# First attention stage: context normalisation, one half of the key squares and query scaling moved from VectorE to GpSimd

## The chip, the cores and the metric

The kernel runs on one core of a Trainium2 chip. A core has five engines with their own instruction streams: TensorE (PE in the profile, its weight loads PEld), VectorE (DVE), ScalarE (ACT), GpSimd (POOL) and SyncE (SP, which here issues DMAs). They meet through semaphores. The metric is the device time of one execution in microseconds (us); the lower, the better.

## What is computed

The reference is a network of four stages on x of shape (64, 64, 128), each added to x through a gate: cross-attention with a context, a soft mixture of experts, a second cross-attention, a routed mixture of experts. The change lies in the first stage alone, cut here to what matters:

```python
x = x + tanh(g_xattn[0]) * xattn(ctx_1024, layernorm(x), mask, ...)

xn = layernorm(ctx, ln_x_g, ln_x_b)         # the context
ln = layernorm(layernorm(x), ln_l_g, ln_l_b)
q  = ln @ W_q
kv = concatenate([xn @ W_kv, ln @ W_kv], axis=1)
q, k, v = heads(q), heads(k), heads(v)      # 2 heads of 64
qn = q / max(norm(q) / sqrt(64), 1e-8) * q_gamma * 64 ** -0.5
kn = k / max(norm(k) / sqrt(64), 1e-8) * k_gamma
out = softmax(mask(qn @ kn.T)) @ v @ W_out + b_out
```

Everything is float32 (some TensorE operands are split into a high and a low part).

## The kernel before

The stage (`stage_attention0`) works through the 64 batches in 8 octets of 8 batches. Two batches of 64 tokens fill the 128 partitions, so an octet has four token tiles 128x128 for x (`x_hat`) and four for the context (`ctx_hat`), and eight key tiles.

Each engine runs its own `body(o)` for o = -1 to 7, written out in full by `walk`. A body has two parts: the head of octet h = o + 1 (normalise, transpose, project to queries, keys and values, squares, root-mean-square scaling, transpose again) and the core of octet o (similarity, softmax, product with the values, output projection). So octet o's softmax and the next octet's projections are interleaved, in an order fixed by hand on each engine. `need(engine, semaphore, n)` is a wait; on an engine everything behind a wait stays behind it.

- **VectorE** in `body(o)`: `x_hat` (L825, four tensor_scalars) and `ctx_hat` (L830, four more), each token tile less its mean, times its inverse deviation; `finish(o - 1)` (the residual, L805, and its statistics); the softmax's maximum, subtraction, row sum and reciprocal; then three squares (L889) with their sums over 64 (L891), for the first half of the keys, the queries and the second half of the keys; the clamp of the root (L894) and its reciprocal (L896); `kn` (L898) and `qn` (L902), keys and queries times that reciprocal. The squares are written to the buffers of `kn` and `qn`.
- **GpSimd** in `body(o)`: probabilities times the reciprocal row sum (L739, two instructions); x plus the gated output bias (L745, read by `finish(o)`); and, as work for the next stage, the low parts of two expert weight tiles (L749, two instructions). Ahead of `body(-1)` it has a preamble: constants, `gated_b_out` (L723), the mask (L726), `slot_gb` (L729), each behind the DMA of its data.
- **ScalarE** copies the projected keys and values out of PSUM in two halves (L965, L979) and the queries (L969), takes the exponentials (L958) and the root of the sums (L989), and writes `kT` (L1005) and `qT` (L1009).
- **TensorE** in `body(o)`: first the transposes of the four `ctx_hat` (L1037) and the four `x_hat` (L1039) of octet o + 1; then the similarity of octet o (L1051 for the mask, L1054); the projections (L1061, L1064, L1069); transposes of the probabilities (L1077), their product with the values (L1084), the output projection (L1093); transposes of `kn` (L1099) and `qn` (L1104). The order at the top of its body is:

```python
need(pe, s["x_hat"], h + 1)
need(pe, s["ctx_hat"], h + 1)
need(pe, s["kT_ready"], h)
for p in range(OP):
    pe.transpose(X[:, p, :], ch[:, p, :], c.ident[:])
```

- **SyncE** issues the input DMAs up front; two small loads (L703, L704) wait for the fifth `ctx_hat`.

The stages are separated by a barrier of all engines.

Of the kernel before, what the change touches and what calls it, by code (L numbers as in the profile page):

```python
# [25 lines left out]
D = 128  # L26
# [16 lines left out]
def need(eng, sem, count):  # L43

    if isinstance(count, int) and count <= 0:
        return
    eng.wait_ge(sem, count)
# [12 lines left out]
def has_core(o):  # L60
    return not (isinstance(o, int) and o < 0)


def has_head(o):
    return not (isinstance(o, int) and o >= OCTETS - 1)
# [541 lines left out]
def stage_attention0(c):  # L607
# [3 lines left out]
    with ExitStack() as ctx:  # L611
# [45 lines left out]
        names = ("wq_loaded cols_loaded mask_loaded ctx_bn ctx_aggr inv_a inv_b inv_done bias_a "  # L657
                 "mask_ready gam_ready gbout_ready zeroed ones_ready x_hat ctx_hat tx kv_in kv_proj kv_copied q_proj "
                 "q_copied squared sum_sq root root_max root_inv kn qn kt qt kT_ready qT_ready sim neg_max shifted "
                 "exped row_sum row_inv probs_normed pt probsT av oT_ready out_proj x_biased x_new bn aggr "  # L660
                 "slots_loaded vecs_loaded slot_bn slot_aggr slot_gb slot_hat slot_tx slot_T slot_hi slot_lo "
                 "w_loaded w_hi wd_loaded gates_loaded gates_ready ident_zeroed ident_ready x_bn "
                 "kept first_aggr first_root first_hat first_scaled first_normed first_tx first_hi norm_loaded")
# [43 lines left out]
        @block.gpsimd  # L707
        def _(pool):
            pool.memset(c.ident[:], 0.0).then_inc(s["ident_zeroed"], 1)
            pool.wait_ge(s["ident_zeroed"], 1)  # L710
            pool.affine_select(out=c.ident[:], in_=c.ident[:], compare_op=ALU.not_equal, fill=1.0, base=0,
                               pattern=[[-1, P]], channel_multiplier=1).then_inc(s["ident_ready"], 1)
            pool.memset(ones[:].bitcast(F32), 0.0).then_inc(s["ones_ready"], 1)
            pool.memset(bias[:].bitcast(F32), 0.0).then_inc(s["ones_ready"], 1)
            pool.wait_ge(s["ones_ready"], 2)
            pool.memset(ones[0:1, :].bitcast(F32), 1.0).then_inc(s["ones_ready"], 1)
            for i in range(2):

                pool.memset(qT[i][:], 0.0).then_inc(s["zeroed"], 1)
            pool.wait_ge(s["cols_loaded"], 16 * 9)  # L720
            pool.tensor_scalar(gam[:, 0:1], gam_raw[:], float(DH) ** -0.5, None, ALU.mult).then_inc(s["gam_ready"], 1)
            pool.wait_ge(s["gates_ready"], 1)
            pool.tensor_scalar(gbout[:], bout[:], c.gates[:, 0:1], None, ALU.mult).then_inc(s["gbout_ready"], 1)  # L723

            pool.wait_ge(s["mask_loaded"], 16)
            pool.tensor_scalar(bias[0:1, :], mask_raw[:], -MASKED, MASKED, ALU.mult, ALU.add  # L726
                               ).then_inc(s["mask_ready"], 1)
            pool.wait_ge(s["vecs_loaded"], 48)
            pool.tensor_scalar(slot_gb[:], slot_cols[:, 0:2], slot_cols[:, 2:3], None, ALU.mult  # L729
                               ).then_inc(s["slot_gb"], 1)  # L730
            pool.wait_ge(s["gbout_ready"], 1)

            def body(o, par):
                if has_core(o):

                    for g in range(2):
                        need(pool, s["row_inv"], 2 * o + g + 1)
                        r = half_of(g)
                        pool.tensor_tensor(pr[:, r, :], pr[:, r, :], over(rs[:, r], P, 2), ALU.mult  # L739
                                           ).then_inc(s["probs_normed"], 1)  # L740
                if has_core(o):

                    need(pool, s["x_hat"], o + 1)
                    xo = c.x[:, bass.ds(4 * o, OP), :]
                    pool.tensor_tensor(xo, xo, over(gbout[:], OP, 1), ALU.add).then_inc(s["x_biased"], 1)  # L745
                    for n, (raw, (hi, lo)) in enumerate(((w0.gate_raw, w0.gate), (w0.up_raw, w0.up))):
                        need(pool, s["w_hi"], 2 * o + n + 1)
                        r = bass.ds(2 * o, 2)
                        pool.tensor_tensor(lo[:, r, :], raw[:, r, :], hi[:, r, :].bitcast(F32), ALU.subtract)  # L749

                if o == OCTETS - 1:
                    pool.wait_ge(s["norm_loaded"], 32)
                    pool.wait_ge(s["first_hat"], 1)
                    pool.tensor_tensor(ready.xn[:], xh[:], over(ready.ng[:], OP, 1), ALU.mult).then_inc(s["first_scaled"], 1)
                    pool.wait_ge(s["first_scaled"], 1)
                    pool.tensor_tensor(ready.xn[:], ready.xn[:], over(ready.nb[:], OP, 1), ALU.add
                                       ).then_inc(s["first_normed"], 1)

            walk(pool, body)

        @block.vector
        def _(dve):
# [46 lines left out]
            def body(o, par):  # L809
# [10 lines left out]
                if has_head(o):  # L820

                    need(dve, s["tx"], h)
                    for p in range(OP):
                        t = 4 * h + p
                        last = dve.tensor_scalar(xh[:, p, :], c.x[:, t, :], c.stats[:, t, 0:1], c.inv[:, bass.ds(t, 1)],  # L825
                                                 ALU.subtract, ALU.mult)
                    last.then_inc(s["x_hat"], 1)
                    for p in range(OP):
                        t = 4 * h + p
                        last = dve.tensor_scalar(ch[:, p, :], ctx_sb[:, t, :], cstats[:, t, 0:1], cinv[:, bass.ds(t, 1)],  # L830
                                                 ALU.subtract, ALU.mult)
                    last.then_inc(s["ctx_hat"], 1)
                if isinstance(o, int) and o == 0:
                    dve.wait_ge(s["slot_hi"], 1)
                    dve.tensor_tensor(w0.slotsT[1][:], se_T, w0.slotsT[0][:].bitcast(F32), ALU.subtract
# [39 lines left out]
                if has_head(o):  # L875


                    k = kv[1 - par][:, :, 0:D]
                    parts = [(k[:, half_of(0), :], sq_k[:, half_of(0), :], slice(0, 8)), (q[:], sq_q[:], slice(16, 24)),
                             (k[:, half_of(1), :], sq_k[:, half_of(1), :], slice(8, 16))]  # L880
                    for n, (src, square, r) in enumerate(parts):
                        if n == 1:
                            need(dve, s["q_copied"], h + 1)
                        else:
                            need(dve, s["kv_copied"], 2 * h + 1 + n // 2)
                        need(dve, s["sum_sq"], 3 * h)
                        need(dve, s["kt"], h)
                        need(dve, s["qt"], h)
                        dve.tensor_tensor(square, src, src, ALU.mult).then_inc(s["squared"], 1)  # L889
                        need(dve, s["squared"], 3 * h + n + 1)  # L890
                        dve.tensor_reduce(ss[:, r], square.rearrange("p b (h d) -> p b h d", h=HEADS), AX.X, ALU.add  # L891
                                          ).then_inc(s["sum_sq"], 1)
                    need(dve, s["root"], h + 1)
                    dve.tensor_scalar(root[:], root[:], RMS_EPS, None, ALU.max).then_inc(s["root_max"], 1)  # L894
                    need(dve, s["root_max"], h + 1)
                    dve.reciprocal(root[:], root[:]).then_inc(s["root_inv"], 1)  # L896
                    need(dve, s["root_inv"], h + 1)
                    dve.tensor_tensor(kn[:].rearrange("p b (h d) -> p b h d", h=HEADS),  # L898
                                      kv[1 - par][:, :, 0:D].rearrange("p b (h d) -> p b h d", h=HEADS),
                                      over(root[:, 0:16].rearrange("p (b h) -> p b h", h=HEADS), DH, 3), ALU.mult  # L900
                                      ).then_inc(s["kn"], 1)
                    dve.tensor_tensor(qn[:].rearrange("p b (h d) -> p (b h) d", h=HEADS),  # L902
                                      q[:].rearrange("p b (h d) -> p (b h) d", h=HEADS),
                                      over(root[:, 16:24], DH, 2), ALU.mult).then_inc(s["qn"], 1)
                if o == OCTETS - 3:
                    dve.wait_ge(s["kept"], 1)
                    for t in range(OP):
# [13 lines left out]
        def _(act):  # L921
# [13 lines left out]
            def body(o, par):  # L935
# [23 lines left out]
                if has_head(o):  # L959

                    need(act, s["kv_proj"], 2 * h + 1)
                    need(act, s["squared"], 3 * (h - 1))
                    need(act, s["kn"], h - 1)
                    need(act, s["av"], h - 1)
                    act.copy(kv[1 - par][:, 0:OB // 2, :], K[:]).then_inc(s["kv_copied"], 1)  # L965
                    need(act, s["q_proj"], h + 1)
                    need(act, s["qn"], h)
                    need(act, s["squared"], 3 * h)
                    act.copy(q[:], X[:, 0:OP, :]).then_inc(s["q_copied"], 1)  # L969
                if has_core(o):  # L970

# [1444 lines left out]
```

## Time and profile before

| | |
|---|---|
| Median of 3 runs | 1566.03 us (1564.68 to 1566.2) |
| Profiled execution | 1569.37 us, span 1567.6 us |
| Busy share of the span: TensorE, VectorE, ScalarE, GpSimd | 90%, 70%, 61%, 34% |
| First attention stage | 0 to 192 us of the span |
| Mean granted clock of TensorE over the span | 0.976 |

The profile is one execution. Times in its rows are microseconds from the span's start, unless they are marked ns. A row of a timeline has the start, the duration (of all instructions of the row together, from the first's start to the last's end), the engine, the line, the operation, the tile written and the tiles read, the shape, the count, and in brackets the idle time of the engine before it with what ended that. A granted clock of 1.00 is TensorE's full speed of 2.4 GHz, 0.50 is 1.2 GHz; one between them is a mean over the stretch.

### The profile page before, as it was taken

How to read it: one execution, taken by the hardware profiler on the slowest of the kernel's cores; microseconds unless marked ns; L12 is line 12 of the kernel's file. 1: busy time of each engine (PE TensorE's matmuls, PEld its weight loads, DVE VectorE, ACT ScalarE, POOL GpSimd, SP SyncE). 2: the span in 40 equal slices, each digit the busy share in tenths (PEclk: the TensorE clock that was granted, in tenths of full speed). 3: DMA queues.
4: the chain of work that ended last, by engine and by line, in shares of the span. 5: the costliest groups of instructions: out<-in, count | busy, mean ns of one | idle time of the engine just before them, and what ended most of it. 6: DMA issues, size and time to landing. Idle time of an engine off the chain costs nothing. (4 is left out here: it accounts for less than half of the span.)

```text
span 1567.6 us, 33228 instructions
## 1 busy us (share of the span) xinstructions
PE 1407.7 (90%) x11869; PEld 1172.0 (75%) x11869; DVE 1104.8 (70%) x2588; ACT 958.3 (61%) x1531; POOL 539.1 (34%) x517
## 2 busy tenths in 40 slices
PE   2777579989999999999999999997899999978995
PEld 1666458878888888888888888886777777766874
DVE  7798576666676766766766666654679999975555
ACT  2778457657666666666666766663566666535552
POOL 2333332232232322322321421311233444445764
PEclk9999799999999999999999999998999999999998
DMA  8100010079980000000000000004000000003336
GB/s 239 52 4 1 5 51 2 1 125 187 39 114 1 1 1 2 1 2 1 2 1 1 2 1 2 1 1 123 1 28 5 15 15 15 18 28 81 91 88 190
DMA packets 124850, 60.43 MB, mean 39 GB/s; under 512 B 41817, under 2 KB 120113, under 8 KB 124562
## 3 DMA queue, kind: packets, MB, share of 16 engines
q1 hardware_dynamic: 120146, 48.92, 16.9%
q0 software_dynamic: 4544, 9.38, 1.8%
q8 instruction: 100, 1.64, 0.4%
q14 instruction: 60, 0.49, 0.1%
HBM read 28.84 MB, written 29.44 MB: 37 GB/s over the span
## 5 line engine op out<-in xcount | busy, mean ns | idle before, releaser
L1410 ACT ACTIVATE gelu<-psG,b_cols 128x512 f32<-128x512 f32 x256 | 176.3, 689 | 174.3 <-PE psG L141 153.7
L1510 PE MATMUL psDown<-w_down,hidden 128*64 128x128 f32 x4096 | 252.0, 276 | 0.6 <-DVE expert_out L1295 0.6
L1289 DVE SCALAR_TENSOR_TENSOR hidden<-psU,b_cols,gelu 128x512 f32<-128x512 f32 x256 | 188.9, 746 | 77.6 <-ACT gelu L1410 52.7
L1510 PEld LDWEIGHTS psDown<-w_down,hidden 128*64 128x64 f32 x4096 | 220.9, 137 | 18.4 <-DVE expert_out L1295 9.0
L1295 DVE TENSOR_TENSOR expert_out<-psDown,b_down 128x512 f32<-128x512 f32 x128 | 88.0, 687 | 148.7 <-PE psDown L1510 148.4
L1242 POOL TENSOR_TENSOR combine_sum<-combine_sum,combineT 128x512 f32<-128x512 f32 x48 | 61.5, 1281 | 346.7 <-ACT combineT L1424 346.7
L1271 POOL TENSOR_TENSOR dispatchT<-dispatchT,dispatch_inv 128x512 f32<-128x512 f32 x64 | 67.7, 1058 | 231.3 <-DVE dispatch_inv L1390 231.3
L1766 POOL TENSOR_TENSOR probs<-probs,row_sum 128x512 f32<-128x512 f32 x64 | 66.4, 1037 | 167.7 <-DVE row_sum L1866 167.5
L139 PE MATMUL psU<-slots_hi,w_up_hi 128*128 128x512 f32 x256 | 103.0, 402 | 10.8 <-DVE hidden L1289 10.7
L139 PE MATMUL psG<-slots_hi,w_gate_hi 128*128 128x512 f32 x256 | 103.3, 403 | 1.8 <-ACT max_c_row L1465 0.7
L141 PE MATMUL psG<-slots_hi,w_gate_lo 128*128 128x512 f32 x256 | 100.4, 392 | 0.0
L141 PE MATMUL psU<-slots_hi,w_up_lo 128*128 128x512 f32 x256 | 100.3, 392 | 0.0
L140 PE MATMUL psU<-slots_lo,w_up_hi 128*128 128x512 f32 x256 | 100.2, 391 | 0.0
L140 PE MATMUL psG<-slots_lo,w_gate_hi 128*128 128x512 f32 x256 | 100.1, 391 | 0.0
L2168 POOL DMA_INDIRECT expert_y<-tile_y,tile_to x78 | 75.2, 965 | 46.7 <-issue 20.3
L1912 ACT ACTIVATE probs<-probs 128x512 f32<-128x512 f32 x64 | 40.5, 632 | 78.7 <-DVE probs L1860 78.0
L1231 POOL TENSOR_TENSOR combineT<-logits,max_c_row 128x512 f32<-128x512 f32 x64 | 83.6, 1312 | 1.5 <-ACT max_c_row L1465 1.5
L1372 DVE TENSOR_TENSOR slots_lo<-psM,slots_hi 128x512 fp32r<-128x512 f32 x128 | 81.9, 681 | 0.3 <-ACT slots_hi L1453 0.3
L1467 ACT ACT_TABLE_LOAD x63 | 80.8, 1283 | 1.1
L1441 ACT ACT_TABLE_LOAD x62 | 79.5, 1283 | 1.1
L1557 PEld LDWEIGHTS psM<-dispatch,x_normed 64*128 64x128 f32 x1024 | 62.1, 187 | 23.6 <-issue 23.6
L2019 PE MATMUL psO<-B,yT 128*128 128x128 f32 x512 | 66.5, 285 | 14.7 <-ACT yT L1924 14.7
(392 smaller groups left out, 3514.6 us busy)
## 6 DMA issues: line engine op xcount, KB each, us to landing
sorted_x<-empty_rows SPq DMA_DIRECT2D x1, 12736.0 KB, 73.4
tile_rows<-sorted_x SPq DMA_DIRECT2D x78, 65.0 KB, 1.9
sorted_x<-empty_rows SPq DMA_DIRECT2D x1, 4544.0 KB, 28.1
ctx<-in_ctx SPq DMA_DIRECT2D x8, 512.0 KB, 7.1
expert_ys<-expert_y SPq DMA_DIRECT2D x16, 256.0 KB, 5.4
x<-in_x SPq DMA_DIRECT2D x4, 512.0 KB, 6.4
w_gate_raw<-in_L_ffn_Wg SPq DMA_DIRECT2D x1, 2048.0 KB, 10.7
w_up_raw<-in_L_ffn_Wu SPq DMA_DIRECT2D x1, 2048.0 KB, 16.2
```

Of the source, the lines that this page charges most:

```text
L139: pe.matmul(out, stationary[0], moving[0], start=start, stop=False, **more)
L140: pe.matmul(out, stationary[0], moving[1], start=False, stop=False, **more)
L141: return pe.matmul(out, stationary[1], moving[0], start=False, stop=stop, **more)
L1231: pool.tensor_tensor(ct[ch % 4][:].rearrange("p t n -> p (t n)"), raw[:, ch, :], mb[:], ALU.subtract).then_inc(s["ct_sub"], 1)
L1289: dve.scalar_tensor_tensor(hid[e][:, half, :], U[half][:], bcol[:, 1, 4 * ch + 2 * e + half:][:, 0:1], gel[half][:], ALU.add, ALU.mult).th ...
L1295: dve.tensor_tensor(eo[g][:], DN[:], over(bd[:, ch, :], OP, 1), ALU.add).then_inc(s["eo_ready"], 1)
L1372: dve.tensor_tensor(lo, M[:, b, :].rearrange("p (t e n) -> p e t n", t=OP, e=2), hi.bitcast(F32), ALU.subtract).then_inc(s["sl_lo"], 1)
L1410: act.activation(gel[half][:], G[half][:], ACT.Gelu, bias=bcol[:, 0, 4 * ch + 2 * e + half:][:, 0:1]).then_inc(s["gelu"], 1)
L1441: act.activation(eb[(ch + 1) % 2][:], eb[(ch + 1) % 2][:], ACT.Exp).then_inc(s["eb_exp"], 1)
L1467: act.activation(warm[:], ones[:], ACT.Gelu)
L1510: last = pe.matmul(DN[e * SEQ:(e + 1) * SEQ, j, :], hid[e][:, half, b * SEQ:(b + 1) * SEQ], wd[:, 2 * ch + e, half, :], start=(half == 0 a ...
L2168: pool.indirect_dma_start(R.groups[TILES[n][0]].ys, bass.IndirectOffsetOnAxis(ap=to[q % SPARE][:, j:j + 1], axis=0), y[q % SPARE][:, j, :] ...
```

## The change

Three operations of the head move from VectorE to GpSimd: the context normalisation `ctx_hat`, the square of the second half of the keys, and the scaling of the queries `qn`. In GpSimd's `body(o)` the new order is: `ctx_hat` of octet h, the two products of the probabilities, the square, `qn`, and then what came before: the bias addition (L745) and the two low parts (L749). `ctx_hat` waits for the transposes of the octet before and for the inverse deviations; the square for the second copy of the keys and values; `qn` for the reciprocal of the root. VectorE keeps the sum over the moved square, and waits for it through a new semaphore, `squared_late`; the counts in ScalarE's waits follow, as VectorE now counts two squares per octet.

```diff
@@ GpSimd, body(o)
+                h = o + 1
+                if has_head(o):
+                    need(pool, s["tx"], h)
+                    need(pool, s["inv_done"], 2 if h < OCTETS // 2 else 4)
+                    for p in range(OP):
+                        t = 4 * h + p
+                        last = pool.tensor_scalar(ch[:, p, :], ctx_sb[:, t, :], cstats[:, t, 0:1], cinv[:, t:t + 1],
+                                                  ALU.subtract, ALU.mult)
+                    last.then_inc(s["ctx_hat"], 1)
                 if has_core(o):
...
                         pool.tensor_tensor(pr[:, r, :], pr[:, r, :], over(rs[:, r], P, 2), ALU.mult
                                            ).then_inc(s["probs_normed"], 1)
+                if has_head(o):
+                    need(pool, s["kv_copied"], 2 * h + 2)
+                    need(pool, s["sum_sq"], 3 * h)
+                    need(pool, s["kt"], h)
+                    late = kv[1 - par][:, half_of(1), 0:D]
+                    pool.tensor_tensor(sq_k[:, half_of(1), :], late, late, ALU.mult).then_inc(s["squared_late"], 1)
+                    need(pool, s["root_inv"], h + 1)
+                    need(pool, s["sum_sq"], 3 * h + 3)
+                    pool.tensor_tensor(qn[:].rearrange("p b (h d) -> p (b h) d", h=HEADS),
+                                       q[:].rearrange("p b (h d) -> p (b h) d", h=HEADS),
+                                       over(root[:, 16:24], DH, 2), ALU.mult).then_inc(s["qn"], 1)
                 if has_core(o):
@@ VectorE, body(o)
-                    for p in range(OP):
-                        t = 4 * h + p
-                        last = dve.tensor_scalar(ch[:, p, :], ctx_sb[:, t, :], cstats[:, t, 0:1], cinv[:, bass.ds(t, 1)],
-                                                 ALU.subtract, ALU.mult)
-                    last.then_inc(s["ctx_hat"], 1)
...
-                        dve.tensor_tensor(square, src, src, ALU.mult).then_inc(s["squared"], 1)
-                        need(dve, s["squared"], 3 * h + n + 1)
+                        if n == 2:
+                            need(dve, s["squared_late"], h + 1)
+                        else:
+                            dve.tensor_tensor(square, src, src, ALU.mult).then_inc(s["squared"], 1)
+                            need(dve, s["squared"], 2 * h + n + 1)
...
-                    dve.tensor_tensor(qn[:].rearrange("p b (h d) -> p (b h) d", h=HEADS),
-                                      q[:].rearrange("p b (h d) -> p (b h) d", h=HEADS),
-                                      over(root[:, 16:24], DH, 2), ALU.mult).then_inc(s["qn"], 1)
@@ ScalarE, body(o)
-                    need(act, s["squared"], 3 * (h - 1))
+                    need(act, s["squared"], 2 * (h - 1))
+                    need(act, s["squared_late"], h - 1)
...
-                    need(act, s["squared"], 3 * h)
+                    need(act, s["squared"], 2 * h)
```

## Rows read from the trace of the kernel before

**Rows 1.** Windows: stretch, length, busy us (count) of five engines, PEclk, DMA, GB/s.

```profile
60.00:165.00 105.00, 82.32 (x564) 70.97 (x564) 94.25 (x202) 83.61 (x120) 41.93 (x30) 1.00 0.01 2
39.50:44.50 5.00, 4.92 (x23) 4.93 (x24) 2.68 (x10) 2.66 (x4) 0.00 (x0) 0.50 1.06 293
```

**Rows 2.** Waits from 55 to 165 us: total us, times, longest.

```profile
PE psX L1037 <- DVE ctx_hat L830: 7.5, 6, 1.7
```

**Rows 3.** Timeline of one octet, 112 to 131 us: start, us, engine, line, operation.

```profile
112.20 0.30 DVE L896 RECIPROCAL rms<-rms 128x24 f32<-128x24 f32 x1
112.53 1.22 DVE L898 TENSOR_TENSOR kn<-kv,rms 128x1024 f32<-128x1024 f32 x1
...
114.74 0.60 PE L1104 MATMUL psK<-ident,qn 128*128 128x128 f32 x4
...
115.96 1.36 ACT L1009 ACTIVATE qT<-psK,qk_gamma 64x512 f32<-64x512 f32 x2
...
116.51 0.63 PE L1037 MATMUL psX<-ident,ctx_hat 128*128 128x128 f32 x4 [1.17 <-DVE ctx_hat L830]
...
117.42 0.35 PE L1051 MATMUL psS<-mask_bias,ones_row 128*128 128x256 f32 x1
...
117.61 1.05 PE L1054 MATMUL psS<-kT,qT 128*128 128x128 f32 x8
...
125.18 1.02 ACT L979 COPY kv<-psK 128x1024 f32<-128x1024 f32 x1 [0.56 <-PE psK L1069]
...
126.36 1.04 DVE L889 TENSOR_TENSOR kn<-kv 128x512 f32<-128x512 f32 x1
...
126.81 1.72 POOL L749 TENSOR_TENSOR w_gate_lo<-w_gate_raw,w_gate_hi 128x512 fp32r<-128x512 f32 x1
...
127.43 0.69 DVE L891 TENSOR_REDUCE sum_sq<-kn 128x8 f32<-128x512 f32 x1
...
128.48 1.26 POOL L749 TENSOR_TENSOR w_up_lo<-w_up_raw,w_up_hi 128x512 fp32r<-128x512 f32 x1
128.74 0.22 ACT L989 ACTIVATE rms<-sum_sq 128x24 f32<-128x24 f32 x1
129.00 0.78 DVE L894 TENSOR_SCALAR rms<-rms 128x24 f32<-128x24 f32 x1 [0.88 <-ACT rms L989]
...
129.81 0.30 DVE L896 RECIPROCAL rms<-rms 128x24 f32<-128x24 f32 x1
```

**Rows 4.** Timeline of the last octet, 150 to 205 us.

```profile
170.96 1.78 PE L1054 MATMUL psS<-kT,qT 128*128 128x128 f32 x8
...
176.99 2.04 POOL L739 TENSOR_TENSOR probs<-probs,row_sum 128x512 f32<-128x512 f32 x2 [11.51 <-DVE row_sum L874]
...
181.44 1.27 POOL L749 TENSOR_TENSOR w_up_lo<-w_up_raw,w_up_hi 128x512 fp32r<-128x512 f32 x1
```

**Rows 5.** Timeline in the expert stage, 216 to 221.5 us.

```profile
216.92 1.04 POOL L1271 TENSOR_TENSOR dispatchT<-dispatchT,dispatch_inv 128x512 f32<-128x512 f32 x1 [6.50 <-DVE dispatch_inv L1390]
216.97 3.83 DVE L1337 TENSOR_SCALAR x_hat<-x,x_stats,x_inv 128x128 f32<-128x128 f32 x4
...
217.92 2.54 POOL L1231 TENSOR_TENSOR combineT<-logits,max_c_row 128x512 f32<-128x512 f32 x2
```

**Rows 6.** Timeline of the start of the stage, 0 to 62 us.

```profile
23.12 0.62 POOL L723 TENSOR_SCALAR gated_b_out<-b_out,gates 128x128 f32<-128x128 f32 x1
...
23.58 1.12 PE L1037 MATMUL psX<-ident,ctx_hat 128*128 128x128 f32 x4 [23.58 <-DMA w_out<-in_L_xattn_W_out]
23.83 3.60 POOL L726 TENSOR_SCALAR mask_bias<-mask_raw 1x4096 fp32r<-1x4096 uint8 x1
...
28.25 0.30 POOL L729 TENSOR_SCALAR slot_gb<-slot_cols 128x2 f32<-128x2 f32 x1 [0.83 <-DMA slot_cols<-in_L_ffn_scale]
...
37.74 0.18 DVE L894 TENSOR_SCALAR rms<-rms 128x24 f32<-128x24 f32 x1 [0.29 <-ACT rms L989]
...
39.58 1.97 PE L1099 MATMUL psX<-ident,kn 128*128 128x128 f32 x8 [5.03 <-DVE kn L898]
```

More of the change, by code:

```diff
@@ L659, in stage_attention0 @@
                  "q_copied squared sum_sq root root_max root_inv kn qn kt qt kT_ready qT_ready sim neg_max shifted "
-                 "exped row_sum row_inv probs_normed pt probsT av oT_ready out_proj x_biased x_new bn aggr "
+                 "exped row_sum row_inv squared_late probs_normed pt probsT av oT_ready out_proj x_biased x_new bn aggr "
                  "slots_loaded vecs_loaded slot_bn slot_aggr slot_gb slot_hat slot_tx slot_T slot_hi slot_lo "
```

## The prediction

> **What bounds the kernel now.** I read the windows first. Between 60 and 165 us, the six middle octets of the first attention stage, VectorE is busy 94.25 of 105 us (90%), GpSimd 41.93, and the granted clock is 1.00 (2.4 GHz) throughout [rows 1]. So VectorE looks like the engine to relieve, and GpSimd like one with room. But a busy share does not say which wait ends last, so I read the waits of that stretch next: TensorE waits for `ctx_hat` six times, 7.5 us in all [rows 2]. The transposes that open an octet start when the context normalisation ends.
>
> The timeline of one octet [rows 3] gives the loop. I count from T0, the end of the reciprocal of the root (112.20 + 0.30 = 112.50). VectorE does `kn`, `qn`, `x_hat` and `ctx_hat`; TensorE's transposes start at 116.51, T0 + 4.0; the similarity of the octet, behind them on TensorE, starts at 117.42; softmax, projections and squares follow, and the next reciprocal ends at 130.11. The period is 17.6 us: 4.0 from T0 to the transposes, 13.6 from there to the next T0. `kT` and `qT` on ScalarE end at 115.96 + 1.36 = 117.32, just before the similarity starts: a second path of almost the same length. Whatever VectorE gains before the transposes is therefore worth 0.1 us at most.
>
> **The change part by part.** *GpSimd's order is the main edit.* Before, the addition of the gated bias to x (L745) and the two weight remainders (L749) ran while VectorE squared, and were over at 128.48 + 1.26 = 129.74, ahead of T0 [rows 3]. Now `qn` stands in front of them and waits for T0, and the next octet's `ctx_hat` stands behind them. So the chain from T0 to the transposes becomes, all on GpSimd: `qn`, L745, L749, L749, four `ctx_hat`.
>
> - `qn`: the product with a broadcast factor took 2.04 us for two with VectorE idle, 1.02 each [rows 4]. Here VectorE's `kn` (1.22 us, two SBUF inputs) starts at the same moment. The nearest row of such a meeting: L749 started at 126.81 into a square that ran until 126.36 + 1.04 = 127.40, and took 1.72 instead of 1.27 [rows 3, 4]; 0.45 us were lost to 0.59 us of overlap. For 1.16 us of overlap that is 0.9, so `qn` takes 1.9. Ends: 1.02 and 1.22 + 1.02 = 2.24; I take 1.9, as the meeting is of the same kind.
> - L745 and L749 twice: 1.27 each with VectorE quiet [rows 4], 1.25 from start to start. VectorE's four `x_hat` fall beside them. In the expert stage four such instructions, started 0.05 us after a GpSimd operation, needed 3.83 us, until GpSimd's three operations were over, and GpSimd's two products of that stretch took 2.54, not longer than usual [rows 5]. So VectorE is what waits: `x_hat` ends near T0 + 6, still ahead of `ctx_hat`. 3 x 1.25 = 3.75. Ends: 3.75 and 3 x 1.72 = 5.2.
> - `ctx_hat`, four 128x128 tensor_scalars: GpSimd's nearest, a 128x128 with one factor from memory, took 0.62 [rows 6]. Ends: 0.30, what it took for 128x2 [rows 6], and 1.24, if the second operation costs as much again. I take 0.62, the row of the same size; four make 2.5.
>
> Together 0.1 (the hand-over) + 1.9 + 3.75 + 2.5 + 0.1 = 8.3 after T0, against 4.0: **+4.3 per octet**.
>
> On this the Trainium skill speaks against the change from one side and for it from the other. GPSIMD Engine Reference, section 4.1, calls GpSimd about half as fast as VectorE with two inputs, but roughly at line rate with one. The one-input row speaks against the second half of that (0.62 us for 128 elements, where the mask's 4096 took 3.60 [rows 6]); by the page the sum would come out 6 us lower (a rival below). SBUF — State Buffer, "Who interferes with whom", says that the engine that comes second to the shared port is blocked for the whole instruction: the `x_hat` row agrees (3.83 us), the L749 row only mostly (0.45 of 0.59); by the page `qn` would end after `kn`, 0.3 us later, 2 us over six octets.
>
> *What VectorE sheds* (the second keys' square, `qn`, `ctx_hat`) is mostly idle time won. One gain is real: the clamp of the root takes 0.78 us, as it meets L749 on GpSimd and ends with it, 129.78 against 129.74 [rows 3]; with GpSimd idle it took 0.18 [rows 6]. GpSimd now has nothing to do there: **-0.6** in each of seven octets.
>
> *The late square* waits for the copy that ends at 125.18 + 1.02 = 126.20, when GpSimd is done with the probabilities. At 1.27 [rows 4] it ends at 127.5, the reduction (0.69) at 128.2; ScalarE's root starts at 128.74 behind a table load [rows 3]. It is hidden with 0.5 us to spare, and at 1.72 still just so. The cover is ScalarE's; if that got faster, the square would show. ScalarE's own waits for squares are only counted anew, and ask for those of the octet before.
>
> *The first octet.* `ctx_hat` was done on VectorE before the weights came; now it comes after all of GpSimd's preamble, which waits for the slot vectors' DMAs: `slot_gb` runs at 28.25 for 0.30 [rows 6]. Four at 0.62 end at 31.0. TensorE's first transposes started at 23.58, when the weights came [rows 6]. **+7.5 us**, with no work in its place, as the key projections, copies and squares are a chain behind them. Ends, by the price above: +6.2 and +9.9. No later DMA is moved by this: the two on SP that wait for the fifth `ctx_hat` have the rest of the stage to land in.
>
> *The clock.* TensorE's last work before the transposes ends at 114.74 + 0.60, some 2.8 us after T0 [rows 3]; with `ctx_hat` at 8.2 it would stand idle for over 5 us. After an idle time of 5.03 us in this stage it did eight transposes in 1.97 us, and the stretch from 39.5 to 44.5 was granted 0.50 (1.2 GHz) though it was full of work [rows 1, 6]; between 60 and 165 us, where idle gaps are below 2 us, the clock never fell [rows 1, 2]. So I expect the transposes and at least half of the similarity at 1.2 GHz: 1.97 for 2 x 0.63 less overlap, 0.9 more; 1.78 against 1.05 for the first half [rows 3, 4], 0.7 more; and 0.3 for part of the second half. **+1.9 per octet**; ends: 0, and 2.4 with all of the second half.
>
> **The sum.** GpSimd's order can delay `ctx_hat` only where L745 and L749 of the octet before stand in front of it: six octets. 7.5 - 0.6 + 6 x (4.3 - 0.6 + 1.9) = 7.5 - 0.6 + 33.6 = 40.5 us. What follows the stage starts at its barrier and shifts whole. The profiled execution took 1569.37 us, 0.2% over the median of 1566.03; 40.5 on the median makes **1606.5 us**.
>
> **The rivals.**
> - *The clock stays up.* Same delays, but the gap on TensorE does not lower the clock: 40.5 - 11.4 = 29.1, so 1595. For it: gaps of up to 1.7 us never lowered it [rows 2]. Against: the row after 5.03 us [rows 6]. Chance 0.20.
> - *GpSimd pays for two scalars twice*: 1.24 per `ctx_hat`, 4 x 0.62 x 7 = 17.4 more: 1624. No row has this form; the one-operation row speaks for half. 0.13.
> - *GpSimd normalises at the pace of the mask row*: 3.60 us for 4096 is 0.88 ns each, 0.11 for 128, on the 0.30 of the shortest one [rows 6]: 0.41 per `ctx_hat`, 4 x 0.21 x 7 = 5.9 less: 1600.5. Against: the 0.62. 0.07. (The Trainium skill's GPSIMD Engine Reference, section 4.1, is the rule behind this case.)
> - *No change*: the place is the wait of TensorE for `ctx_hat` in the six octets, the point that decides is T0 + 4.0. If GpSimd's four stages before and in it ended by then, the stage would keep the 7.5 us of the first octet and win 7 x 0.6 = 4.2 and 6 x 0.1 = 0.6: +2.7, so 1568.7, inside the 0.2% (3.1 us) that a measurement can tell. Against: even the cheapest rows make 0.1 + 1.02 + 3.75 + 4 x 0.30 = 6.1. For: only GpSimd's idle share. 0.03.
> - My forecast: 0.55. Something else, either way: 0.02.
>
> **How the numbers follow.** The forecast is the likeliest case. The lower end, 1589, takes the clock's rival with cheap `ctx_hat` (1595 - 6); the upper, 1625, takes the dear one. Slower by over 0.2% are all cases but the fourth and half of the rest: 0.95; within 0.2%: 0.03; faster: 0.02.
>
> **What would show it.** In the profile after: the first transposes (L1037) near 31 us, not 23.6; an octet's period near 23 us, not 17.6, or 21 if the clock stays; the waits led by TensorE for `ctx_hat` on GpSimd, some 5 us each; on GpSimd `qn`, L745, L749, L749, `ctx_hat` back to back; `x_hat` stretched to several times its 1.1 us for four; the clamp at 0.18; a granted clock well under 1.00 in the middle octets. The prediction is wrong if `ctx_hat` ends before T0 + 5, if the first octet is not late, or if the stage after takes up the delay.

## The result and the profile after

The changed kernel takes 1611.65 us (median of 8 runs, 1610.03 to 1614.57) against 1566.3 us before: a ratio of 1.029, 95% interval 1.0279 to 1.0301. It is 45 us slower where 40.5 were forecast. The profiled execution took 1612.22 us.

The first view is the windows of the profile after, with the columns of [rows 1]: the stretch that holds the octets.

```profile
50.00:210.00 160.00, 105.20 (x648) 95.20 (x646) 108.24 (x183) 99.49 (x142) 80.73 (x71) 0.87 0.01 2
```

VectorE's share has fallen from 90% [rows 1] to 68%, GpSimd's has risen from 40% to 50%, and the granted clock was 1.00 before and is 0.87 here. But a share also falls when the stretch grows. The same columns from the second T0 to the last, six octets in each kernel, before and after:

```profile
59.60:165.85 106.25, 82.47 (x564) 71.13 (x564) 95.43 (x203) 84.64 (x122) 42.41 (x30) 1.00 0.01 2
66.57:210.10 143.53, 92.91 (x564) 84.66 (x564) 98.77 (x168) 84.69 (x122) 75.74 (x66) 0.86 0.01 2
```

VectorE has 35 instructions fewer and is no less busy (95.43 us, then 98.77): what it gave away came back as longer `x_hat` instructions, 4.75 us for four in the timeline below, where the four that start at 114.28 in the trace before took 1.11. Its share fell because the octets grew. The waits of 60 to 205 us (total, times, longest) name the place. The longest in that view, GpSimd's own wait for the softmax's row sums (55.7 us), is left out: it was there before (63.8 us from 55 to 165 us).

```profile
...
PE psX L1053 <- POOL ctx_hat L740: 35.7, 6, 6.0
DVE neg_max L880 <- PE psS L1070: 31.1, 7, 5.4
...
POOL qn L758 <- DVE rms L914: 12.4, 6, 2.3
```

TensorE's wait for `ctx_hat` was 7.5 us for six [rows 2] and is 35.7; VectorE's wait for the similarity follows from it. One octet in the timeline after, to be laid beside [rows 3] (`qn` is now L758, the bias addition L765, the low parts L769, `ctx_hat` L740, `x_hat` L845):

```profile
135.45 1.04 POOL L755 TENSOR_TENSOR kn<-kv 128x512 f32<-128x512 f32 x1 [1.37 <-ACT kv L995]
...
136.62 0.69 DVE L909 TENSOR_REDUCE sum_sq<-kn 128x8 f32<-128x512 f32 x1 [1.26 <-POOL kn L755]
137.66 0.22 ACT L1005 ACTIVATE rms<-sum_sq 128x24 f32<-128x24 f32 x1
137.92 0.18 DVE L912 TENSOR_SCALAR rms<-rms 128x24 f32<-128x24 f32 x1 [0.61 <-ACT rms L1005]
...
138.13 0.30 DVE L914 RECIPROCAL rms<-rms 128x24 f32<-128x24 f32 x1
138.47 1.22 DVE L916 TENSOR_TENSOR kn<-kv,rms 128x1024 f32<-128x1024 f32 x1
138.51 2.08 POOL L758 TENSOR_TENSOR qn<-q,rms 128x512 f32<-128x512 f32 x1 [2.02 <-DVE rms L914]
...
139.61 4.75 DVE L845 TENSOR_SCALAR x_hat<-x,x_stats,x_inv 128x128 f32<-128x128 f32 x4
...
140.56 1.27 POOL L765 TENSOR_TENSOR x<-x,gated_b_out 128x512 f32<-128x512 f32 x1
...
141.79 1.26 POOL L769 TENSOR_TENSOR w_gate_lo<-w_gate_raw,w_gate_hi 128x512 fp32r<-128x512 f32 x1
...
143.01 1.27 POOL L769 TENSOR_TENSOR w_up_lo<-w_up_raw,w_up_hi 128x512 fp32r<-128x512 f32 x1
144.26 3.37 POOL L740 TENSOR_SCALAR ctx_hat<-ctx,ctx_stats,ctx_inv 128x128 f32<-128x128 f32 x4
...
147.72 1.09 PE L1053 MATMUL psX<-ident,ctx_hat 128*128 128x128 f32 x4 [5.97 <-POOL ctx_hat L740]
...
149.68 1.91 PE L1070 MATMUL psS<-kT,qT 128*128 128x128 f32 x8
...
162.04 0.30 DVE L914 RECIPROCAL rms<-rms 128x24 f32<-128x24 f32 x1
```

Read GpSimd's lines from 138.51 down: `qn`, bias, low part, low part, `ctx_hat` stand against each other without a gap, and TensorE starts 0.09 us after the last. T0 is 138.43, the transposes start 9.29 us later (4.01 before), the next T0 is 162.34: an octet of 23.9 us, where it was 17.6. The start of the stage, as in [rows 6]:

```profile
27.72 0.30 POOL L729 TENSOR_SCALAR slot_gb<-slot_cols 128x2 f32<-128x2 f32 x1
28.01 3.12 POOL L740 TENSOR_SCALAR ctx_hat<-ctx,ctx_stats,ctx_inv 128x128 f32<-128x128 f32 x4
...
31.27 1.09 PE L1053 MATMUL psX<-ident,ctx_hat 128*128 128x128 f32 x4 [31.27 <-POOL ctx_hat L740]
```

The 44 us in pieces, from the ends of the root's reciprocal (T0) in the two profiles; the next stage's first VectorE instruction starts at 193.01 before and 237.40 after:

| piece | before | after | difference | forecast |
|---|---|---|---|---|
| start to the first T0 | 38.26 | 46.14 | +7.9 | +7.5 |
| first T0 to the second | 21.34 | 20.43 | -0.9 | -0.6 |
| the six octets after it | 106.25 | 143.53 | +37.3 | +33.6 |
| last T0 to the next stage | 27.16 | 27.30 | +0.1 | 0 |

The octets' +37.3 is 6.2 us for each of six. The time behind the stage is not part of it: that is 1.5 us shorter in the profile after.

### The profile page after: what moved, and what is told of

The parts are those of the page before. It is cut to its first block and busy times, and to the rows that moved or that the text cites. A ratio compares the mean times of both kernels' runs of the same rounds, so it can differ in the third digit from the quotient of the medians.

```text
span 1610.5 us, 33251 instructions
## 1 busy us (share of the span) xinstructions
PE 1415.6 (88%) x11869; PEld 1182.0 (73%) x11869; DVE 1107.7 (69%) x2540; ACT 957.6 (59%) x1531; POOL 583.2 (36%) x565
## 5 line engine op out<-in xcount | busy, mean ns | idle before, releaser
L1928 ACT ACTIVATE probs<-probs 128x512 f32<-128x512 f32 x64 | 40.5, 632 | 78.3 <-DVE probs L1876 77.6
L1541 PE MATMUL psOut<-expert_out,combineT 128*64 128x128 f32 x1024 | 78.1, 273 | 0.4 <-DVE expert_out L1311 0.4
```

Of the source, the lines that this page charges most:

```text
L1541: last = pe.matmul(OUT[r, t, :], ct[ch % 4][:, t, r], eo[g][:, j, :], start=first and j < 2, stop=(ch == CH - 1), skip_group_check=True)
```

## The experiments

Each run is compared with the kernel before on the same chip. Where a stage is compared, the time is that of the next stage's first VectorE instruction, as in the table.

**The first octet alone (start_early).** The first octet's `ctx_hat` goes ahead of GpSimd's waits for its preamble's data; the rest is the change.

```diff
+            pool.wait_ge(s["inv_done"], 2)
+            for p in range(OP):
+                last = pool.tensor_scalar(ch[:, p, :], ctx_sb[:, p, :], cstats[:, p, 0:1], cinv[:, p:p + 1],
+                                          ALU.subtract, ALU.mult)
+            last.then_inc(s["ctx_hat"], 1)
             pool.wait_ge(s["cols_loaded"], 16 * 9)
...
-                if has_head(o):
+                if has_head(o) and has_core(o):
                     need(pool, s["tx"], h)
```

> The change, with the first octet's context normalisation put ahead of GpSimd's waits for its preamble's data. Theory (the first octet is late because it stands behind the slot vectors' wait): the first transposes are back near 23.6 us, everything after is 7.7 us earlier and the octets keep their 23.9 us: 1604 us. Rival (something else holds the first octet as long, so its delay costs nothing): 1611 us, with ScalarE's or VectorE's first copies and squares no earlier than after the change.

1606.25 us (1603.66 to 1607.88), ratio 1.0256 (1.0238 to 1.0273). In the profiled execution (1603.66) the transposes start at 23.27, wait for the weights again, and the first T0 is 38.24, where it was 38.26 in the kernel before. The octets keep 23.8 us; the next stage starts at 228.98, 8.4 us earlier than after the change. So the first octet's delay is the place behind the slot vectors' wait. It is worth 8 us of the stage in the two profiles; the medians are 5.4 us apart, as this profiled execution was the fastest of the four runs.

**The clock alone (filled).** The gap on TensorE is filled with transposes whose results nobody reads.

```diff
                     last.then_inc(s["qt"], 1)
+                if 0 <= o < OCTETS - 2:
+                    for n in range(40):
+                        pe.transpose(T[:, OP + n % OP, :], c.ident[:], c.ident[:])
```

> The change, with 40 extra transposes of the identity on TensorE in each of the six gaps ahead of the late transposes, written to a part of PSUM that is free then; their results are not used. Theory (the fall of the granted clock in the gap costs 1.6 us of each of six octets): the clock stays at 1.00, the four transposes take 0.63 us and not 1.09, half a similarity 1.05 and not 1.91, the octet 22.3 us and not 23.9: 1602 us. Rival (the low clock falls on work that something else hides): durations as above, octet still 23.9, 1611 us. If the extra work runs past the end of the normalisation, the octet grows instead.

1605.12 us (1604.88 to 1605.8), ratio 1.0246 (1.0229 to 1.0263). The timeline of the filled kernel:

```profile
117.58 3.44 POOL L740 TENSOR_SCALAR ctx_hat<-ctx,ctx_stats,ctx_inv 128x128 f32<-128x128 f32 x4
...
121.11 0.63 PE L1053 MATMUL psX<-ident,ctx_hat 128*128 128x128 f32 x4 [1.71 <-issue]
...
122.14 1.05 PE L1070 MATMUL psS<-kT,qT 128*128 128x128 f32 x8
...
133.82 0.30 DVE L914 RECIPROCAL rms<-rms 128x24 f32<-128x24 f32 x1
...
143.45 0.63 PE L1053 MATMUL psX<-ident,ctx_hat 128*128 128x128 f32 x4 [1.64 <-issue]
```

The same work has its full-speed durations (0.63 for 1.09, 1.05 for 1.91), with `ctx_hat` as late as ever (T0 is 111.71; an idle time of 1.7 us remains). From the transposes to the next T0 it is 134.12 - 121.11 = 13.0 us, against 14.6 with the gap empty (162.34 - 147.72): the clock costs 1.6 us per octet. Before the change this stretch took 13.6 us [rows 3]; the missing 0.6 is what the clamp no longer takes, 0.18 for 0.78. The octet is 22.3 us, and the next stage starts at 228.34, 9.1 us earlier than after the change. The median moved 6.5 us and not 9: the rest of the execution, from the next stage on, is 1.8 us longer in this profile than in that of the change (1603.2 - 228.34 against 1610.5 - 237.40), and that rest varied without a pattern over the profiles here, from 1372.7 (ctx_back) to 1375.3 (ctx_only).

**The normalisation alone on GpSimd (ctx_only).** From the kernel before, only `ctx_hat` moves; square and `qn` stay on VectorE, so that nothing on GpSimd waits for T0.

```diff
@@ VectorE: the four ctx_hat instructions removed
@@ GpSimd, body(o), kernel before
+                h = o + 1
+                if has_head(o):
+                    need(pool, s["tx"], h)
+                    need(pool, s["inv_done"], 2 if h < OCTETS // 2 else 4)
+                    for p in range(OP):
...
+                    last.then_inc(s["ctx_hat"], 1)
```

> The kernel before, with the context normalisation alone on GpSimd (square and query scaling stay on VectorE, so nothing on GpSimd waits for T0). Theory (place in GpSimd's queue is what costs, not GpSimd's pace): the normalisation starts as soon as the low parts are done, 0.4 us before T0, and ends near T0 + 3.2; the octets stay between 17.4 and 18.2 us, only the first one is late by 7.7: 1572 to 1578 us. Rival (GpSimd's 3.4 us instead of VectorE's 1.1 are the cost): each octet is 2.3 us longer, and with the clock's fall 4: 1588 to 1600 us.

1576.13 us (1574.29 to 1577.87), ratio 1.0056 (1.0039 to 1.0073), in the forecast stretch. Most of the 9.5 us over the kernel before is the first octet, which stands behind GpSimd's preamble here too: the first T0 is 45.63 for 38.26. In the timeline of a later octet T0 is 137.95:

```profile
136.32 1.25 POOL L758 TENSOR_TENSOR w_up_lo<-w_up_raw,w_up_hi 128x512 fp32r<-128x512 f32 x1
...
137.56 4.43 POOL L740 TENSOR_SCALAR ctx_hat<-ctx,ctx_stats,ctx_inv 128x128 f32<-128x128 f32 x4
...
142.09 0.63 PE L1041 MATMUL psX<-ident,ctx_hat 128*128 128x128 f32 x4 [1.30 <-POOL ctx_hat L740]
```

Here the four even take 4.43 us, a third more than after the change: one of them, started 0.36 us after VectorE's `kn`, took 2.05, the three others 0.79 to 0.84. But they start before T0, and the transposes start 4.14 us after it (4.01 before): the octet is 17.76 us, 0.13 longer. GpSimd's pace is hidden; its place in the queue was not.

**The normalisation back on VectorE (ctx_back).** The change without its largest move.

```diff
@@ GpSimd: the four ctx_hat instructions of the change removed
@@ VectorE, body(o)
                     last.then_inc(s["x_hat"], 1)
+                    for p in range(OP):
+                        t = 4 * h + p
+                        last = dve.tensor_scalar(ch[:, p, :], ctx_sb[:, t, :], cstats[:, t, 0:1], cinv[:, bass.ds(t, 1)],
+                                                 ALU.subtract, ALU.mult)
+                    last.then_inc(s["ctx_hat"], 1)
```

> The change, with the context normalisation back on VectorE (square and query scaling stay on GpSimd, the bias addition and the low parts still run after T0). Theory A (the port): GpSimd's three products after T0 block VectorE's normalisations, x_hat ends at T0 + 5.9 as after the change, ctx_hat at T0 + 7, the transposes start there after an idle time of 4 us at the low clock: octet 21.6 us, 1590 us. Theory B (only the place of ctx_hat in GpSimd's queue costs): VectorE is done by T0 + 3.5, the octet is 16.9 us, 1561 us.

1589.28 us (1588.29 to 1589.94), ratio 1.0145 (1.0128 to 1.0162): theory A, which said 1590. That the number fits so closely is in part luck: the octets are 20.9 to 22.0 us, 21.3 in the mean where 21.6 were forecast, as the clock had not fallen yet at the transposes of two of the six (0.63 us). One octet, with T0 at 122.44:

```profile
123.62 4.74 DVE L837 TENSOR_SCALAR x_hat<-x,x_stats,x_inv 128x128 f32<-128x128 f32 x4
...
127.03 1.26 POOL L761 TENSOR_TENSOR w_up_lo<-w_up_raw,w_up_hi 128x512 fp32r<-128x512 f32 x1
128.29 1.10 DVE L842 TENSOR_SCALAR ctx_hat<-ctx,ctx_stats,ctx_inv 128x128 f32<-128x128 f32 x4
...
129.50 1.09 PE L1050 MATMUL psX<-ident,ctx_hat 128*128 128x128 f32 x4 [3.73 <-DVE ctx_hat L842]
```

The four `x_hat` take 4.74 us and are over 0.07 us after GpSimd's last product; the four `ctx_hat` behind them, with GpSimd idle, take 1.10. So pushing the three products behind T0 is harmful even where no normalisation waits behind them on GpSimd: VectorE's own normalisations are then held up until they are over.

**The three products out of the way (lows_late).** All three moves stay; the bias addition returns to its place behind the probabilities, the low parts go behind the next octet's `ctx_hat`.

```diff
@@ GpSimd, body(o)
                     last.then_inc(s["ctx_hat"], 1)
+                if has_core(o) and o > 0:
+                    lows(o - 1)
                 if has_core(o):
...
+                if has_core(o):
+                    need(pool, s["x_hat"], o + 1)
+                    xo = c.x[:, bass.ds(4 * o, OP), :]
+                    pool.tensor_tensor(xo, xo, over(gbout[:], OP, 1), ALU.add).then_inc(s["x_biased"], 1)
                 if has_head(o):
                     need(pool, s["kv_copied"], 2 * h + 2)
...
+                if o == OCTETS - 1:
+                    lows(o)
```

`lows(o)` holds the two instructions of L749 with their waits; the old place behind `qn` is empty.

> The change with GpSimd's other work moved out of the way: the bias addition back behind the probabilities, the two low parts of an octet behind the next octet's context normalisation. All three moved operations stay on GpSimd. Theory (place in the queue): T0 to the transposes shrinks from 9.3 to 0.1 + 2.1 + 3.4 + 0.1 = 5.7 us; the idle time on TensorE shrinks to 2.7 us, and whether the clock falls is open. With the clock up an octet is 13.0 + 5.7 = 18.7 us and the time 1579; with it down 20.3 us and 1589. The first octet is still late by 7.7. Rival (GpSimd is busy with too much wherever it stands): octets above 21 us, 1595 or more.

1585.6 us (1583.82 to 1587.22), ratio 1.0123 (1.0108 to 1.0139), between the two cases. T0 is 125.97 in this timeline:

```profile
128.12 3.43 POOL L746 TENSOR_SCALAR ctx_hat<-ctx,ctx_stats,ctx_inv 128x128 f32<-128x128 f32 x4
...
131.65 0.63 PE L1057 MATMUL psX<-ident,ctx_hat 128*128 128x128 f32 x4 [2.35 <-POOL ctx_hat L746]
...
132.72 1.92 PE L1074 MATMUL psS<-kT,qT 128*128 128x128 f32 x8
```

The transposes start 5.7 us after T0, as forecast. The clock falls in four of the six octets (19.6 to 20.0 us) and not in the two others (18.7 each): after an idle time of 2.35 us the transposes above still ran at 2.4 GHz (0.63) and the similarity behind them at 1.2 (1.92). Of the change's 6.2 us per octet the order of GpSimd's queue explains 4.5, with what the clock returns (from 23.9 to 19.4 in the mean of six). The other 1.7 remain with `qn` and `ctx_hat` on GpSimd: from T0 to the transposes it is 5.7 us, where it was 4.0.

**The price of the second operation (one_scalar).** The change with the mean left out of the context normalisation: one multiplication, one factor.

```diff
-                        last = pool.tensor_scalar(ch[:, p, :], ctx_sb[:, t, :], cstats[:, t, 0:1], cinv[:, t:t + 1],
-                                                  ALU.subtract, ALU.mult)
+                        last = pool.tensor_scalar(ch[:, p, :], ctx_sb[:, t, :], cinv[:, t:t + 1], None, ALU.mult)
```

> The change, with the mean left out of the context normalisation (one multiplication with one factor per token instead of a subtraction and a multiplication), to price the second operation. If it is what made 0.62 us into 0.84, four take 2.5 us and not 3.4, each octet is 0.9 us shorter and the time is 1606 us. If the operation count does not matter (the extra is contention with VectorE), four take 3.4 again and the time stays at 1611 us.

1607.9 us (1606.29 to 1609.84), ratio 1.0266 (1.025 to 1.0282). The same place in GpSimd's timeline:

```profile
142.55 2.51 POOL L740 TENSOR_SCALAR ctx_hat<-ctx,ctx_inv 128x128 f32<-128x128 f32 x4
```

Four take 2.51 us and not 3.37. The second operation with its factor costs 0.2 us per instruction, in the same queue and beside the same work on VectorE. The octets are 23.0 us in the mean, 0.9 shorter, as forecast.

**The kernel before with GpSimd idle at the clamp (before_lows), and the same with square and `qn` on GpSimd (best).** In both the low parts of an octet wait for the next octet's similarity:

```diff
+                if has_core(o) and o > 0:
+                    need(pool, s["sim"], 2 * o + 1)
+                    lows(o - 1)
```

> The kernel before, nothing moved between engines, but the two low parts of an octet run on GpSimd behind the next octet's first half of the similarity, so that GpSimd is idle when VectorE clamps the root. Theory (the clamp's 0.78 us is a wait for the shared port): the clamp takes 0.18, each of seven octets is 0.6 us shorter, 1562 us. Rival (the clamp waits for something else, or the low parts now hold up another operation of VectorE): 1566 us or more.

> As before_lows, and with the second square and the query scaling on GpSimd, the context normalisation on VectorE. Theory (VectorE's saved time was no time of the loop; the loop runs over the keys' scaling, kT, qT and ScalarE): no faster than before_lows; x_hat waits for the query scaling on GpSimd until T0 + 2.2, ctx_hat ends at T0 + 4.2 and the transposes start 0.3 us later than in the kernel before: 1563 to 1566 us. Rival (VectorE's 90% were the bound): VectorE has 1.7 us less per octet, the octet is 16 us or below, 1555 us.

before_lows: 1563.81 us, ratio 0.9987 (0.9978 to 0.9996). best: 1563.76 us, ratio 0.9986 (0.9976 to 0.9995). The octets are 17.23 and 17.24 us (17.63 before). From before_lows, with T0 at 127.61:

```profile
127.10 0.18 DVE L899 TENSOR_SCALAR rms<-rms 128x24 f32<-128x24 f32 x1 [0.88 <-ACT rms L994]
...
127.84 0.58 ACT L1006 COPY oT<-psS 64x512 f32<-64x512 f32 x1
...
128.47 1.16 PE L1098 MATMUL psT<-w_out,oT 128*128 128x128 f32 x8 [1.26 <-ACT oT L1006]
...
129.47 1.04 PE L1104 MATMUL psX<-ident,kn 128*128 128x128 f32 x8
...
131.80 0.63 PE L1042 MATMUL psX<-ident,ctx_hat 128*128 128x128 f32 x4 [0.86 <-ACT kT L1010]
```

The clamp is 0.18, so its 0.78 was a wait for GpSimd. The gain is 0.4 us per octet and not the 0.6 expected: ScalarE's copies and the output projection on TensorE, which stand ahead of the transposes of `kn` in both kernels, now end 0.75 us after `kn` (129.63 against 128.88; before it was 0.15), so that these transposes start 1.9 us after T0 (1.3 before), and the context transposes wait for `kT`. The same place before, where T0 is 112.50 and `kn` ends at 113.75 [rows 3]:

```profile
112.74 1.16 PE L1093 MATMUL psT<-w_out,oT 128*128 128x128 f32 x8 [1.26 <-ACT oT L1001]
...
113.81 1.09 PE L1099 MATMUL psX<-ident,kn 128*128 128x128 f32 x8
```

The two kernels are the fastest measured, by 0.1%, and equal. In best, VectorE is busy 86.09 us in the six octets (91.19 in before_lows), and nothing more was gained: VectorE's 90% was not the bound.

## Why the prediction came out as it did

- **GpSimd's order.** The mechanism held: the wait, its place and the order are those of the timeline after. The sum of 8.3 us from T0 to the transposes was 9.3 us. Two terms were too small: `ctx_hat` 3.4 and not 2.5, `qn` 2.08 and not 1.9; the three products were 3.70 for 3.75. The step that failed is the row chosen for `ctx_hat`: one operation with one factor (0.62). one_scalar prices that form at 0.63 and the second operation at 0.2 more. The rival that doubled it (1.24) erred more, the other way.
- **The port.** `x_hat` took 4.75 us, one of the four slipping in per GpSimd instruction, and the products of GpSimd kept their 1.27. `qn` ended 0.9 us after `kn`, where alone it takes 1.02 [rows 4]. By the rule of the Trainium skill that the later engine is blocked for the whole instruction (SBUF — State Buffer, "Who interferes with whom") it would have taken 2.2, by my own ratio 1.9. The measured 2.08 lies between, nearer to the rule, and does not decide it; that GpSimd is held up by `kn` both say.
- **The pace.** The Trainium skill's "1-input is roughly line-rate" (GPSIMD Engine Reference, section 4.1) does not agree with this trace for this form, two operations with a factor per partition: 0.78 us per 128x128 in the first octet, where VectorE takes 1.10 for four with GpSimd idle (ctx_back). The rival built on it is refuted by the same rows.
- **What VectorE shed.** It was worth nothing, as forecast, but here it did not become idle time: the stretched `x_hat` used it up (95.43 us busy in six octets before, 98.77 after). That it is worth nothing without the delays too is shown by best. The clamp did fall to 0.18.
- **The late square** was hidden: its sum ends at 137.31, ScalarE's root starts at 137.66, 0.35 us to spare where 0.5 were named.
- **The first octet.** +7.9 for +7.5, and start_early returns it. That this came out so close is luck: four `ctx_hat` took 3.12 us and not 2.5, but `slot_gb` ran at 27.72 and not at 28.25. From profile to profile it runs between 27.45 (ctx_back) and 30.17 (one_scalar), when its DMA lands late, and what stands behind it shifts with it.
- **The clock.** It fell as forecast, and cost 1.6 us per octet, not 1.9; filled isolates it. The rival in which it stays up is refuted.

The misses have different signs: in each octet +0.9 and +0.2 for GpSimd's two terms and -0.3 for the clock. By the table the six octets miss by +3.7 us, and with +0.4, -0.3 and +0.1 around them the stage misses by 3.9; the median misses by 5.

## What to carry to other kernels

Idle time alone does not make an engine a place for work on the loop's path: ask what stands before it in that engine's order, and what its last release is. Here three harmless products became the path because an instruction with a late wait was put in front of them and a needed one behind them. The delay also opened a gap on TensorE, and was paid a second time through the clock: 1.6 us in each of six octets. And a share of busy time that falls is no proof of relief where the period grows.

## What the runs showed of the hardware

- A VectorE instruction of 128x24 waited for the end of a GpSimd product: 0.78 us against 0.18 (before_lows).
- GpSimd's product of a tile with itself took 1.04 us (L755), as with one factor for 128 elements (1.02 [rows 4]); with two different tiles 1.27 (L769).
- The clock fell after 2.35 us without work on TensorE in some octets of lows_late and not in others, with the same idle time to 0.1 us.
